# An eight-core recommender tower kernel: rows gathered, stored and loaded in eight parts of 16, one wide slot split in two, and one layer-0 block moved to a later slot

### Which function is being tuned?

```python
e = stack([tbl_f[ids[:, f]] for f in range(32)], axis=1)      # (1024, 32, 16), 32 tables
x0 = xk = e
for W in (W0, W1, W2):                                         # W0 (32,32,64), W1 and W2 (32,64,64)
    xk = relu(einsum('bmd,bhd,mhk->bkd', x0, xk, W))
    outs.append(sum(xk, axis=2))                               # (1024, 64) each
h = concatenate([concatenate(outs, axis=1), dense_ctx], axis=1)   # (1024, 208)
h = maximum(h @ W_top1 + b_top1, 0)                            # 512 wide
h = maximum(h @ W_top2 + b_top2, 0)                            # 256 wide
y = h @ W_top3                                                 # (1024, 1)
```

### What does the change do?

The rows are cut into eight parts of 16 for the gathers, the scratch and the loads; the chunks for the computation stay as they were, and a chunk of 32 rows is made of two parts. Each part has four gathers, and its own semaphores. Parts 2 to 7 each have their gathers behind one state. SyncE stores parts 0 and 1 as before; parts 2 to 7 are stored by GpSimd, with one DMA that writes both copies, issued after the gathers of the next part (part 7 at once when its gathers have landed). For these parts the gathered rows lie in another order over the partitions, so that the scratch is written in one run. `m_rep` of a part comes in two pieces, tiles 0 to 4 and 5 to 7. The wide slot is split into one slot for chunk 2, ahead of layer 1 of chunk 4, and one for chunk 3 behind it, so that there are ten slots. Layer 0 of chunk 4 goes from the start of slot 5 to behind two units of slot 6. GpSimd takes two tiles of slot 4 in place of four. The gate that held back the loads of the top layers' weights stays at slot 6.

The diff, cut to its core:

```diff
--- before.py
+++ after.py
@@ -23,13 +23,22 @@
 COLS = [b * D for b in CB]
 HALF = [n // 2 for n in COLS]
 QUARTER = [n // Q for n in COLS]
-GATHERS = [b // Q for b in CB]
-GATHER0 = [sum(GATHERS[:c]) for c in range(NC)]
 MAXC = max(COLS)
+
+
+
+PB = 16
+NP = BCORE // PB
+PCOLS = PB * D
+PQ = PCOLS // Q
+PARTS = [list(range(BO[c] // PB, (BO[c] + CB[c]) // PB)) for c in range(NC)]
+CHUNK_OF = {p: c for c in range(NC) for p in PARTS[c]}
+GATHERS = PB // Q
 
 T = M // Q
 ST = M // 2 // Q
 PRODUCTS = T // 2 + 1
+L0_FIRST = 2
 UNIT = 4 * 256
 RING, POOL_RING = 8, 3
 ONCE = 1, T // 2
@@ -37,42 +46,37 @@
 
 
 
-SLOTS = [(1, [0]), (1, [1]), (2, [0]), (2, [1]), (1, [2]), (1, [3]), (1, [4]), (2, [2, 3]), (2, [4])]
+SLOTS = [(1, 0), (1, 1), (2, 0), (2, 1), (1, 2), (1, 3), (2, 2), (1, 4), (2, 3), (2, 4)]
 NS = len(SLOTS)
-SLOT_OF = {(l, c): i for i, (l, chunks) in enumerate(SLOTS) for c in chunks}
-WIDE = 7
-REP_SET = [0, 1, 0, 1, 0, 1, 0, None, 1]
+SLOT_OF = {s: i for i, s in enumerate(SLOTS)}
 WARM = 12, 6
-
-GATHERS_BEHIND = {8: (0, 1), 12: (0, 2), 16: (1, 1), 20: (1, 2), 28: (2, 1)}
 
 REP_BY_PE = (0, 0), (0, 1), (1, 0), (1, 1), (2, 0), (2, 1), (4, 0), (5, 0)
 REP_AFTER = {0: 3, 1: 1, 3: 0, 4: 3}
-POOL_TILES = {4: 4, 5: 6, 6: 6, 7: 6, 8: 6}
+POOL_TILES = {4: 2, 5: 6, 6: 6, 7: 6, 8: 6, 9: 6}
 POOL_FROM = 4
-L0_AT = {3: (0, 2), 4: (2, 3), 5: (0, 4)}
-
-
-COPIES = {1: [(3, 0), (3, 1)], 2: [(4, 1)], 3: [(5, 1)], 4: [(6, 0), (6, 1)], 5: [(7, 0)],
-          6: [(7, 1), (8, 0), (8, 1)]}
-
-
-
-LOADS = [("store", 0, 0), ("w2", 0, 0), ("m", 0, 0), ("m", 0, 1), ("store", 1, 0), ("m", 0, 2), ("m", 0, 3), ("m", 1, 0), ("m", 1, 1), ("store", 2, 0),
-         ("x", 2, 0), ("m", 2, 0), ("m", 2, 1), ("store", 3, 0), ("x", 3, 0), ("m", 3, 0), ("m", 3, 1), ("m", 2, 2),
-         ("store", 4, 0), ("x", 4, 0), ("m", 4, 0), ("m", 4, 1), ("m", 3, 2), ("m", 4, 2),
-         ("copies", 0, 6)]
+L0_AT = {3: (0, 2), 4: (2, 3), 6: (2, 4)}
+
+
+COPIES = {i - 2: [(i, v) for v in range(2) if (i, v) not in REP_BY_PE] for i in range(3, NS)}
+
+
+GATHERS_BEHIND = {2: (0, 1), 3: (0, 2), 4: (1, 1), 5: (1, 2), 6: (2, 1), 7: (0, 3)}
+
+LOADS = [("store", 0, 0), ("w2", 0, 0), ("m", 0, 0), ("m", 0, 1), ("store", 1, 0), ("m", 0, 2), ("m", 0, 3), ("m", 1, 0), ("m", 1, 1)]
+for _p in range(2, NP):
+    LOADS += [("x", _p, 0), ("m", _p, 0), ("m", _p, 1)]
 
 
 def m_pieces(c):
 
     if c == 0:
         return [(t, t + 2) for t in range(0, T, 2)]
-    return ((0, 4), (4, T)) if c < BY_SQUARES else ((0, 2), (2, PRODUCTS), (PRODUCTS, T))
+    return ((0, 4), (4, T)) if c < BY_SQUARES else ((0, PRODUCTS), (PRODUCTS, T))
 
 
 def cols(i):
-    return sum(COLS[c] for c in SLOTS[i][1])
+    return COLS[SLOTS[i][1]]
 
 
 def pooled(i):
...
@@ -239,19 +243,25 @@
         y_taken = sem("y_taken")
         out_done = sem("out_done")
 
-        def rep_at(i, v, n):
-
-            c = SLOTS[i][1][n]
-            return (rep[(v + 1) % 2][:, n, :] if i == WIDE else rep[REP_SET[i]][:, v, :])[:, 0:COLS[c]]
+        def rep_at(i, v):
+
+            return rep[i % 2][:, v, 0:cols(i)]
 
         def m_loaded(eng, c, t1):
 
-            for j, (t0, _) in enumerate(m_pieces(c)):
-                if t0 < t1:
-                    eng.wait_ge(m_in[c][j], 16)
-
-        def gathered_all(eng, c):
-            eng.wait_ge(gathered[c], 16 * GATHERS[c])
+            for p in PARTS[c]:
+                for j, (t0, _) in enumerate(m_pieces(c)):
+                    if t0 < t1:
+                        eng.wait_ge(m_in[p][j], 16)
+
...
@@ -276,30 +286,30 @@
         @block.sync
         def _(sp):
             sp.dma_start(ids_sb[:, :], ids).then_inc(ids_in, 16)
-            def store(c):
-
-                n, n4 = COLS[c], QUARTER[c]
-                gathered_all(sp, c)
+            def store(p):
+
+                gathered_all(sp, p)
                 for again in range(2):
-                    row = x0_dram[c][M * again:M * again + 1, :]
-                    dst = bass.AP(row.tensor, row.offset, [[n4, Q], [n, M], [1, n4]])
-                    sp.dma_start(dst, gath[c][:, :, :].rearrange("r g d -> r (g d)")).then_inc(x0_stored[again], 16)
-
-            def load_x_rep(c):
-
-                row = x0_dram[c][0:1, :]
-                src = bass.AP(row.tensor, row.offset, [[COLS[c], M], [0, Q], [1, COLS[c]]])
-                sp.wait_ge(x0_stored[0], 16 * (c + 1))
-                sp.dma_start(x_rep[c][:, :], src).then_inc(xrep_in[c], 16)
-
-            def load_m(c, j):
-
-                n, (t0, t1) = COLS[c], m_pieces(c)[j]
-                row = x0_dram[c][t0:t0 + 1, :]
-                src = bass.AP(row.tensor, row.offset, [[n, M], [T * n, Q], [1, (t1 - t0) * n]])
-                for again in range(2):
-                    sp.wait_ge(x0_stored[again], 16 * (c + 1))
-                sp.dma_start(m_rep[c][:, t0:t1, :], src).then_inc(m_in[c][j], 16)
+                    row = x0_dram[p][M * again:M * again + 1, :]
+                    dst = bass.AP(row.tensor, row.offset, [[PQ, Q], [PCOLS, M], [1, PQ]])
+                    sp.dma_start(dst, gath[p][:, :, :].rearrange("r g d -> r (g d)")).then_inc(x0_stored[p], 16)
+
+            def load_x_rep(p):
+
+                c = CHUNK_OF[p]
+                row = x0_dram[p][0:1, :]
+                src = bass.AP(row.tensor, row.offset, [[PCOLS, M], [0, Q], [1, PCOLS]])
+                sp.wait_ge(x0_stored[p], 16)
+                sp.dma_start(x_rep[c][:, p - PARTS[c][0], :], src).then_inc(xrep_in[p], 16)
+
+            def load_m(p, j):
+
+                c = CHUNK_OF[p]
+                t0, t1 = m_pieces(c)[j]
+                row = x0_dram[p][t0:t0 + 1, :]
+                src = bass.AP(row.tensor, row.offset, [[PCOLS, M], [T * PCOLS, Q], [1, (t1 - t0) * PCOLS]])
+                sp.wait_ge(x0_stored[p], 32 if c < BY_SQUARES else 16)
+                sp.dma_start(m_rep[c][:, p - PARTS[c][0], t0:t1, :], src).then_inc(m_in[p][j], 16)
 
             for step, c, j in LOADS:
                 if step == "store":
...
@@ -322,44 +331,54 @@
 
         @block.gpsimd
         def _(pool):
-            pool.wait_ge(rows_ready, 1)
-            for c in range(NC):
-                for g in range(GATHERS[c]):
-                    n = GATHER0[c] + g
-                    if n in GATHERS_BEHIND:
-                        signal, i = GATHERS_BEHIND[n]
-                        pool.wait_ge(state_ready[signal], i)
+            def store(p):
+
+
+                gathered_all(pool, p)
+                row = x0_dram[p][0:1, :]
+                dst = bass.AP(row.tensor, row.offset, [[PQ, 128], [M * PCOLS, 2], [1, PQ]])
+                src = gath[p][:, :, :].rearrange("r g d -> r (g d)")
+                pool.dma_start(dst, src[:, None, :].to_broadcast([128, 2, PQ])).then_inc(x0_stored[p], 16)
+
+            for p in range(NP):
+                if p in (0, BY_SQUARES):
+                    pool.wait_ge(rows_ready, 1 + (p > 0))
+                if p in GATHERS_BEHIND:
+                    l, count = GATHERS_BEHIND[p]
+                    pool.wait_ge(state_ready[l], count)
+                for g in range(GATHERS):
+                    n = GATHERS * p + g
                     pool.indirect_dma_start(
-                        out=gath[c][:, g, :], out_offset=None, in_=tables,
+                        out=gath[p][:, g, :], out_offset=None, in_=tables,
                         in_offset=bass.IndirectOffsetOnAxis(ap=rows_sb[:, n:n + 1], axis=0),
-                    ).then_inc(gathered[c], 16)
+                    ).then_inc(gathered[p], 16)
+                if CHUNK_OF[max(p - 1, 0)] >= BY_SQUARES:
+                    store(p - 1)
+            store(NP - 1)
             for n, (i, k) in enumerate(POOL_UNITS):
-                chunks, count = SLOTS[i][1], unit_tiles(i)
+                c, count = SLOTS[i][1], unit_tiles(i)
                 t = T - POOL_TILES[i] + count * k
-                pool.wait_ge(rep_in[i][1], 32 * len(chunks))
+                pool.wait_ge(rep_in[i][1], 32)
                 if n >= POOL_RING:
 
                     pool.wait_ge(pool_used, n - POOL_RING + 1)
-                unit = prod_pool[:, n % POOL_RING, 0:count * cols(i)].rearrange("p (t c) -> p t c", t=count)
-                at = 0
-                for c in chunks:
-                    m_loaded(pool, c, T)
-                    state_rep = rep_sb[i][1][:, None, at:at + COLS[c]]
-                    last = nc.gpsimd.tensor_tensor(unit[:, :, at:at + COLS[c]], m_rep[c][:, t:t + count, :],
-                                                   state_rep.to_broadcast([128, count, COLS[c]]), ALU.mult)
-                    at += COLS[c]
-                last.then_inc(pool_ready, 1)
+                m_loaded(pool, c, T)
+                tiles = m_tiles(c, t, t + count)
+                state_rep = parts_of(rep_sb[i][1][:, :])[:, None, :, :]
+                dst = prod_pool[:, n % POOL_RING, 0:count * cols(i)].rearrange("p (t a x) -> p t a x", t=count, x=PCOLS)
```

(83 more changed lines are left out.)

34 lines of the change are left out of this document (16 added, 18 removed).

### What does the profiler show before the change?

One profiled execution on the slowest core, in us unless ns is written; L12 is line 12 of the kernel. 1 busy time (PEld: TensorE's weight loads), 2 busy tenths in 40 slices (PEclk: granted clock), 3 DMA queues, 4 the chain that ended last, 5 costly groups with the idle time before them and its releaser, 6 DMA issues.

```text
span 126.0 us, 2111 instructions; the slowest of 8 cores (116.5 to 126.0 us)
## 1 busy us (share of the span) xinstructions
PE 97.3 (77%) x812; PEld 65.8 (52%) x812; DVE 76.2 (60%) x100; ACT 18.3 (15%) x46; POOL 73.5 (58%) x59
## 2 busy tenths in 40 slices
PE   4861939995939960007994999988995899999993
PEld 4861738884919750005962566543551133256691
DVE  2031028749790597001999999908949999992111
ACT  0401602400000120001100100304031303020111
POOL 0178627373835888720691000999949979999100
PEclk9999985999996899855599999999999999999999
DMA  2892575670389515997269981287923300000000
GB/s 60 202 297 53 129 233 146 110 285 5 51 156 290 153 17 100 274 257 234 63 174 271 279 310 54 45 200 174 360 78 79 87 0 0 3 16 0 0 0 0
DMA packets 10184, 16.52 MB, mean 131 GB/s; under 512 B 2459, under 2 KB 7085, under 8 KB 10174
## 3 DMA queue, kind: packets, MB, share of 16 engines
q1 hardware_dynamic: 4814, 11.34, 30.4%
q10 hardware_dynamic: 4336, 4.79, 14.3%
q0 software_dynamic: 1024, 0.26, 3.8%
HBM read 12.94 MB, written 0.52 MB: 107 GB/s over the span
## 4 chain that ended last, share of the span: by engine, by line
PE 29%; DMA 25%; POOL 14%; another core or an unknown queue 12%; issue 10%; DVE 3%; ACT 3%; SPq 1%; DVEq 0%; ACTq 0%; POOLq 0%
PE slot_acc L614 16%; DMA m_rep<-x_scratch 9%; POOL gath L332 9%; DMA gath<-in_tables,rows_sb 5%; DMA early_sb<-in_early 5%; POOL prod_pool L348 5%; DMA rep_sb<-state 4%; DVE prod L392 3%; PE rep L669 2%; PE rep L560 2%; DMA x_scratch<-gath 2%; PE rep L688 1%; PE rep L604 1%; ACT state L475 1%
## 5 line engine op out<-in xcount | busy, mean ns | idle before, releaser
L392 DVE TENSOR_TENSOR prod<-m_rep,rep 128x1024 f32<-128x1024 f32 (+1 forms) x61 | 55.4, 970 | 19.5 <-PE rep L604 10.9
L614 PE MATMUL slot_acc<-prod,w_sb 128*64 128x128 f32 (+2 forms) x464 | 51.0, 362 | 5.1 <-issue 3.3
L348 POOL TENSOR_TENSOR prod_pool<-m_rep,rep_sb 128x512 f32<-128x512 f32 (+1 forms) x23 | 41.6, 1843 | 21.1 <-DMA rep_sb<-state 20.4
L332 POOL DMA_INDIRECT gath<-in_tables,rows_sb x32 | 31.7, 992 | 22.1 <-ACT state L475 9.6
L614 PEld LDWEIGHTS slot_acc<-prod,w_sb 128*64 128x64 f32 x464 | 31.8, 149 | 21.6 <-issue 8.4
L614 PE MATMUL slot_acc<-prod_pool,w_sb 128*64 128x256 f32 (+1 forms) x112 | 17.8, 429 | 0.9 <-POOL prod_pool L348 0.9
L604 PE MATMUL rep<-state,early_sb 128*128 128x128 f32 (+1 forms) x32 | 7.3, 379 | 11.8 <-ACT state L475 11.8
L392 DVE TENSOR_TENSOR layer_prod<-m_rep,x_rep 128x1024 f32<-128x1024 f32 (+1 forms) x6 | 12.2, 2060 | 4.3 <-DMA m_rep<-x_scratch 4.3
L614 PEld LDWEIGHTS slot_acc<-prod_pool,w_sb 128*64 128x64 f32 x112 | 7.6, 137 | 8.9 <-POOL prod_pool L348 3.7
L604 PEld LDWEIGHTS rep<-state,early_sb 128*128 128x128 f32 x32 | 5.3, 231 | 13.2 <-ACT state L475 12.2
L509 ACT COPY rep<-rep_sb 128x512 f32<-128x512 f32 (+1 forms) x12 | 6.4, 552 | 36.4 <-DMA rep_sb<-state 23.2
(11 more groups left out here) (42 smaller groups left out, 33.6 us busy)
## 6 DMA issues: line engine op xcount, KB each, us to landing
m_rep<-x_scratch SPq DMA_DIRECT2D x6, 768.0 KB, 10.4
m_rep<-x_scratch SPq DMA_DIRECT2D x5, 512.0 KB, 6.9
rep_sb<-state ACTq DMA_DIRECT2D x20, 128.0 KB, 2.7
m_rep<-x_scratch SPq DMA_DIRECT2D x4, 256.0 KB
wt_sb<-in_wt SPq DMA_DIRECT2D x2, 512.0 KB
x_rep<-x_scratch SPq DMA_DIRECT2D x3, 256.0 KB, 3.0
early_sb<-in_early ACTq DMA_DIRECT2D x1, 544.0 KB, 5.9
early_sb<-in_early ACTq DMA_DIRECT2D x1, 512.0 KB, 7.4
```

The lines of the kernel that those rows point to most:

```text
L332: pool.indirect_dma_start(out=gath[c][:, g, :], out_offset=None, in_=tables, in_offset=bass.IndirectOffsetOnAxis(ap=rows_sb[:, n:n + 1], a ...
L348: last = nc.gpsimd.tensor_tensor(unit[:, :, at:at + COLS[c]], m_rep[c][:, t:t + count, :], state_rep.to_broadcast([128, count, COLS[c]]), ...
L392: return nc.vector.tensor_tensor(dst, in0, in1[:, None, :].to_broadcast(list(in0.shape)), ALU.mult)
L614: last = nc.tensor.matmul(acc[i % 2][K * a:K * a + K, 0:len(chunks) * h], w_sb[l][:, v, t0 + k, :], tile[:, :, a, :], start=start and k == ...
```

### How long did it take before?

| what | value |
|---|---|
| time, median of 3 runs | 127.88 us (126.94 to 128.64) |
| time of the profiled execution | 127.76 us |
| its span on the slowest core, core 5 | 126.0 us |
| spans of the eight cores | 116.5 to 126.0 us |
| busy: TensorE / VectorE / GpSimd / ScalarE | 97.3 / 76.2 / 73.5 / 18.3 us |
| DMA, whole span | 16.52 MB, mean 131 GB/s |

### What did the forecast say?

TensorE bounds the last third, so gains could come only between 40 and 90 us. Span 126.0 - 6.5 + 4 = 123.5 us, with 1.8 us outside about 125.3, called 125.0 us; range 119.5 to 130.5.

### What happened to the run time?

The kernel now needs 3.9% more time.

The changed kernel takes 133.12 us (median of 4 runs, 132.10 to 134.25) beside 128.26 us for the kernel before on the same chip. The ratio is 1.039, with a 95% interval of 1.022 to 1.055: slower. The forecast was 125.0 us. Medians and ranges here are of all runs, while ratios leave out those in which some cores ran slower by chance, and where an experiment has no interval its ratio is the quotient of the two means of the runs that are left.

A forecast was written before the change was run, and what follows sets the result against it.

The forecast's parts named there:

- The first step: TensorE's 9.84 us wait ahead of chunk 2's replication, taken as a victim of the load burst: half comes back, -5 us.
- The second step: Behind chunk 4's burst, VectorE stands 3.40 us for a replicated state: half of it comes back, -1.5 us.
- The third step: Each part's store issued only after the next part's gathers, so layer 0 of chunk 2 starts late: +2 us.
- The fourth step: Late layer 0 of chunk 4: no time by its loads, but state only some 5 us before slot 7: +2 us.
- The fifth step: Split of the wide slot is even: its entry cost 1.29 us, and the last slot has that wait now.
- strongest way to the other side: 9.84 us stall stays, late stores delay chunks 2 and 3, slot 7 waits: 131.5 us; slower by over 2% 0.21.

### Why was the prediction wrong?

Predicted were 125.0 us, by a gain of 6.5 us from shorter bursts of loads and a loss of 4 us; measured were 133.12 us, 4.9 us slower than before.

The main cause in the changed kernel is the new place of layer 0 of chunk 4, beside GpSimd's work. Inside slot 6 VectorE's two layer-0 products run beside GpSimd's products and take 5.7 to 7.2 us on the eight cores, where they take 2.9 us alone; TensorE waits for them, and the state they lead to comes just ahead of slot 7, which is built on it. From the start of slot 5 to the last slot's state the kernel before needs 38.5 us and the changed one 47.2 us, of which 2.33 us are layer 0's own matmuls. A kernel that differs by one wait, GpSimd held until those two products are done, took 130.24 us (ratio 1.018), the stretch fell to 42.1 us, and the span of the median core fell from 127.9 to 123.6 us, where it was 121.4 us before the change.

The second cause is the data path by parts, and the two do not add up. In all four kernels that follow the wide slot is split; the ratios are to the kernel before, those of the first row quotients of two means without an interval.

| loads | layer 0 of chunk 4 at the start of slot 5 | inside slot 6 |
|---|---|---|
| by chunks, as before | 1.006 (130.21 us) | 1.053 (136.23 us) |
| by parts, as changed | 1.036 (134.72 us) | 1.039 (133.12 us, the changed kernel) |

Either move alone costs 3 to 5 per cent, and both together no more than one. With the loads by parts, layer 0 of chunk 4 at its old place takes 2.9 us and the stretch after it is 38.1 us as before, but its data come late (VectorE waits up to 6.0 us for them). So putting layer 0 back would not have saved the changed kernel.

The first step: half of a 9.84 us wait of TensorE comes back, since the burst of loads beside it gets shorter (-5 us). It was mis-sized, and its cause was not shown. No other core of the kernel before waited as much as 0.9 us at that place. At the start of slot 5, where all that was gained and lost before it has come together, the median core stood at 74.1 us where it stood at 75.2, and the slowest at 75.24 against 79.40 us, although 2.33 us of matmuls had been moved out from ahead of it. So at most 1.1 us was won on the median core and 4.2 us on the slowest. What TensorE waited for was ScalarE's write of a state, whose matmuls had ended 10 us earlier:

```profile
56.94 0.38 ACT L475 ACTIVATE state<-layer_acc 128x256 f32<-128x256 f32 x1 [10.31 <-remote]
```

What held ScalarE stays open, as the trace names no releaser and no run was made on it. On core 7 of the changed kernel a wait of 10.34 us stands elsewhere, ahead of layer 0 of chunk 2, for m_rep.

The second step: shorter waits for replicated states, half of a 3.40 us wait of VectorE (-1.5 us). The wait was misread. Shorter bursts did shorten a replication behind one: the second DMA of slot 5's replicated state landed 8.1 us after its issue (median of the eight cores, 2.7 to 11.5) before and 6.2 us (4.2 to 8.5) after. But the 3.40 us stood one slot later, on the replication of chunk 4's layer-0 state, which came at 79.40 us:

```profile
79.81 5.04 ACTq L499 DMA_DIRECT2D rep_sb<-state  x8
84.90 1.11 ACT L509 COPY rep<-rep_sb 128x512 f32<-128x512 f32 x2 [5.11 <-issue]
```

The four DMAs that the copies needed landed in 2.6 to 2.8 us each, so there was no burst in this wait to be halved. The changed kernel has the same batch of eight ahead of slot 7 (5.33 us on core 7), and VectorE waits 3.7 to 5.0 us there.

The third step: late stores cost 2 us ahead of layer 0 of chunk 2. The mechanism was there and under-sized. VectorE waited 6.3 to 10.8 us for m_rep there, against 0.5 to 3.4 us and then 0.7 to 1.7 us for the second piece, and the layer-0 state of chunk 2 came at a median of 50.4 us against 47.2 us. The store of part 3 and the x_rep load that waits for it, on core 7 (GpSimd, then SyncE):

```profile
34.78 0.76 POOL L341 DMA_DIRECT2D x_scratch<-gath  x1
...
40.84 0.51 SPq L303 DMA_DIRECT2D x_rep<-x_scratch  x1
```

Six microseconds pass between issue and the next step. Issuing the store from SyncE as soon as its rows were gathered did not cut the wait (5.5 to 10.1 us), as the store then lay behind the loads of the part before it, but gave 131.31 us, ratio 1.018; with the old gates of the gathers too it was 130.77 us, ratio 1.006 (1.000 to 1.012), clear of the changed kernel's 1.039 (1.022 to 1.055). So some 3 per cent hang on the order of stores and gates, and it is won later than at chunk 2; by what wait exactly stays open. No run joins this repair with GpSimd held back, so what both together would leave is not known.

The fourth step: the late layer 0 of chunk 4 adds 2 us ahead of slot 7 and nothing else. This is the step that failed most: the stretch in which it lies grew by 6.4 us besides the matmuls moved in. The wait ahead of slot 7 was there, 1.0 to 2.8 us of TensorE and 3.7 to 5.0 us of VectorE, near its size. What it left out is that the products had company. The trace of before had both cases. VectorE on core 0, layer 0 of chunk 4, with GpSimd waiting for a state:

```profile
67.95 1.23 DVE L392 TENSOR_TENSOR layer_prod<-m_rep,x_rep 128x1024 f32<-128x1024 f32 x1 [4.26 <-DMA m_rep<-x_scratch]
71.38 1.76 DVE L392 TENSOR_TENSOR layer_prod<-m_rep,x_rep 128x1536 f32<-128x1536 f32 x1 [2.21 <-DMA m_rep<-x_scratch]
```

and on core 5, layer 0 of chunk 3, VectorE and GpSimd:

```profile
61.76 6.34 DVE L392 TENSOR_TENSOR layer_prod<-m_rep,x_rep 128x1024 f32<-128x1024 f32 x2
...
60.83 5.65 POOL L348 TENSOR_TENSOR prod_pool<-m_rep,rep_sb 128x1024 f32<-128x1024 f32 x2 [6.52 <-DMA rep_sb<-state]
```

The pair of products is 1.23 + 1.76 = 2.99 us alone and 6.34 us where GpSimd multiplies. Moving it into a slot in which GpSimd is busy throughout should have been priced at 3 to 4 us, with the wait ahead of slot 7 on top; GpSimd held back until the products were done took 5.1 us out of the stretch.

The fifth step, that the split of the wide slot is even, held within what was measured: with the split alone (and GpSimd's smaller share of slot 4) the kernel took 130.21 us (128.39 to 135.60) beside 128.62 us, and its stretch to the last state was 38.0 us against 38.5.

The prediction's strongest way to the other side, 131.5 us by late stores and a wait ahead of slot 7, came nearer than the forecast, though it too left out the products beside GpSimd.

### What carries over to other kernels?

Work that is moved to a later place is priced with what runs beside it there: read the duration of the same instruction in both kinds of company before the move. A wait for loads at the place that the work leaves need not go away with it; the next work there can inherit it (with the slots alone changed, slot 5 waited 7.48 us for its own tiles). When loads are cut into smaller parts, look at where each part's store stands in its queue: here a store waited some 6 us behind the loads of the part before. A wait seen on one core is no gain for the median core. And two changes that are each slower need not add up, so each is put back alone before either is blamed.

### What did the runs show of the hardware?

The products of layer 0 read both operands from SBUF (`m_rep` and `x_rep`); the products of the slots read one of them from PSUM (`rep`). Only the first are stretched beside GpSimd. On core 3 of the changed kernel, the durations in ns (min/median/max) of each kind:

```profile
L412 DVE TENSOR_TENSOR prod<-m_rep,rep x52: 679/1215/1222, 19.2 to 117.6; 128x1024 f32<-128x1024 f32 x44, 128x512 f32<-128x512 f32 x8
...
L369 POOL TENSOR_TENSOR prod_pool<-m_rep,rep_sb x16: 2360/2372/3875, 62.6 to 117.5; 128x1024 f32<-128x1024 f32 x16
L412 DVE TENSOR_TENSOR layer_prod<-m_rep,x_rep x6: 1224/1751/3899, 45.9 to 84.8; 128x1024 f32<-128x1024 f32 x3, 128x1536 f32<-128x1536 f32 x3
```

On this core the slot products never exceed 1222 ns, while GpSimd is busy for most of the last slots; a layer-0 product takes up to 3899 ns where 1751 is its time alone, and a GpSimd product up to 3875 where 2372 is its median. 1751 + 2372 = 4123 ns is near both, as if one stood still until the other was done. The Trainium skill has this in "SBUF — State Buffer", section "Who interferes with whom": a VectorE instruction with two SBUF inputs contends with a GpSimd instruction that reads SBUF, and one with at most one SBUF input, outside the two-port modes, does not. The traces here agree, with 6.97 us against 2.89 us for the pair of layer-0 products and about 1.15 us for a slot product in either company (on core 7 five in 5.74 us beside GpSimd's products, and nine in 10.26 us with GpSimd mostly waiting).
